# A third pair's first products put ahead of the first pair's half-tiles, and the last tile summed in other PSUM banks

### What is the reference?

```python
h = gelu(cond @ W0 + b0); h = gelu(h @ W1 + b1)
att = softmax(h @ W2 + b2)                       # 64 x 8
agg_w = einsum('bk,koi->boi', att, weight)       # a 64 x 64 mix for each batch
z0 = einsum('boi,bih->boh', agg_w, x) + (att @ bias_k)[:, :, None]
y = z0 @ weight.T + bias + (z0 @ A.T) @ B.T      # A, B of the batch's adapter, rank 16
out = x + y                                      # 64 x 64 x 1024
```

### What was edited?

Pair 2's P1 and P2 now run before the four half-tiles of pair 0. The half-tiles of pair 1 then stand singly behind P6, P7, P5 and P3 of pair 2, so the last of them comes ahead of P4, not after it. ScalarE and VectorE are put into the order that goes with it; pair 2's A22 is split early. On the queue, the sums of weights are written to DRAM ahead of the two loads of x, pair 3's raw x is asked for as soon as S2 and A22 of pair 2 are split, and `b_sel` of pair 1 and the stores of pair 0 follow it. The last tile's two halves are summed in `group_x`, not `out_ps`, and its first half's z is split in two parts, each after its own part of P4.

```diff
 # SyncE
-            sp.wait_ge(wn_summed, WN + 1)
-            for i in range(2):
-                load_x(i, i)
             sp.wait_ge(ws_hi_ready, 1)
             sp.wait_ge(ws_lo_ready, 1)
             for g, part in enumerate((ws_hi, ws_hi, ws_lo)):
                 sp.dma_start(ws_dram[g, :, :]...).then_inc(ws_out, 16)
+            for i in range(2):
+                load_x(i, i)
...
-            first_tile(1)
+            reload_blk(1)
+            sp.wait_ge(xs_lo_ready["S2"], split_by(PLAIN_PAIRS))
+            sp.wait_ge(xs_lo_ready["A22"], split_by(PLAIN_PAIRS))
+            load_raw(PLAIN_PAIRS + 1)
+            for i in range(2):
+                refill(1, i)
+                store(0, i)
+            reload_x(1, 0)
...
 # ScalarE, ahead of the loop over pairs
-            z11_high(1)
             z12_high(1)
+            z11_high(1)
+            copy_p1(PLAIN_PAIRS)
             blk_high(1, 0)
+            for i in (1, 0):
+                t_high(1, i)
...
 # VectorE, pair 2 (new order)
+                    z_low(1, "21", u[:, 2, :, :])
+                    z_low(1, "22", c22_raw[:])
+                    blk_low(1, 1)
+                    left_low(q, "S1")
+                    left_low(q, "S4")
+                    make_u2(q)
+                    add_x(1, 0, 0)
...
+                    make_c12(q)
+                    p_12(q)
+                    add_x(1, 1, 1)
+                    make_c21(q, 0)
+                    left_low(q + 1, "A12")
+                    make_c21(q, 1)
...
 # VectorE, last pair
                     make_c21(q, 0)
+                    z21_low_last(0)
                     make_c21(q, 1)
-                    z_low(q, "21", u[:, 2, :, :])
+                    z21_low_last(1)
...
 # TensorE
-            for i in range(2):
-                for h in range(NH):
-                    mix_z(0, i, h)
             def body(q):
                 products(q, "P1")
+                if is_pair(q, PLAIN_PAIRS):
+                    products(q, "P2")
+                    for i in range(2):
+                        for h in range(NH):
+                            mix_z(0, i, h)
+                    for i in (1, 0):
+                        mix_p(1, i)
+                    products(q, "P6")
+                    mix_z(1, 0, 0)
+                    products(q, "P7")
+                    mix_z(1, 0, 1)
+                    products(q, "P5")
+                    mix_z(1, 1, 0)
+                    products(q, "P3")
+                    mix_z(1, 1, 1)
+                    products(q, "P4")
+                    return
...
 # TensorE, mix_z
+                if very_last:
+                    result = group_x[:, h, :]
+                    pe.wait_ge(c12_made, q)
+                else:
+                    result = out_ps[h][:]
+                    if not (is_pair(q, 0) and i == 0):
+                        pe.wait_ge(half_added, half_by(q, i, h) - 2)
```

More of the change, by code:

```diff
@@ L320, in adaln_ffn @@
         z_lo_ready = {name: sem(f"z_lo_{name}") for name in QUADS}
+        last_hi_ready = sem("last_hi_ready")
+        last_lo_ready = sem("last_lo_ready")
         p_owned = sem("p_owned")
@@ L552, in first_tile @@
                 reload_x(q, 0)
-            def second_tile(q):
-                reload_x(q, 1)
-                refill(q, 1)
-            first_tile(1)
-            def body(q):
[L561 to L566, removed]
+            reload_blk(1)
[6 more added lines that the diff above has]
+            reload_x(1, 0)
+            def body(q):
+                if is_pair(q, PLAIN_PAIRS):
+                    reload_x(1, 1)
+                else:
+                    store(q - 2, 1)
+                    if not is_pair(q, LAST):
+                        sp.wait_ge(xs_lo_ready["A22"], split_by(q))
+                        load_raw(q + 1)
+                    reload_x(q - 1, 1)
+                    refill(q - 1, 1)
                 if not is_pair(q, LAST):
@@ L650, in z12_high @@
                 act.wait_ge(c12_made, q)
+                act.wait_ge(half_done, half_by(q - 1, 0, 1))
                 z_high("12", u[:, 0, :, :])
@@ L661, in z21_high, with z21_high_last @@
                 z_high("21", u[:, 2, :, :])
+            def z21_high_last(n):
+                act.wait_ge(c21_made, LAST * NPART + (n + 1 - NPART))
+                act.activation(quad(z_hi, "21")[:, n, :], u[:, 2, n, :], ACT.Copy).then_inc(last_hi_ready, 1)
             def blk_high(q, i):
@@ L772, in _ @@
             left_high_first("S3", 1, 0)
+            act.wait_ge(mix_summed, OG // 2)
+            left_high(PLAIN_PAIRS, "A22", None)
             act.wait_ge(plain_done, plain_by(1, 0, 1, 0))
@@ L779, in _ @@
             left_high_first("S2", 1, 1)
+            z12_high(1)
             z11_high(1)
-            z12_high(1)
+            copy_p1(PLAIN_PAIRS)
             blk_high(1, 0)
+            for i in (1, 0):
+                t_high(1, i)
             def body(q):
@@ L786, in body @@
                 z21_high(q - 1)
-                left_high(q, "A22", None if is_pair(q, PLAIN_PAIRS) else (q - 1, "P4"))
-                if is_pair(q, PLAIN_PAIRS):
-                    act.wait_ge(mix_summed, OG // 2)
+                if not is_pair(q, PLAIN_PAIRS):
+                    left_high(q, "A22", (q - 1, "P4"))
                 z22_high(q - 1)
                 blk_high(q - 1, 1)
-                copy_p1(q)
-                for i in (1, 0):
-                    t_high(q - 1, i)
+                if not is_pair(q, PLAIN_PAIRS):
+                    copy_p1(q)
+                    for i in (1, 0):
+                        t_high(q - 1, i)
                 left_high(q, "S1", (q, "P1"))
@@ L810, in body @@
                     t_high(q, 0)
-                    z21_high(q)
+                    act.wait_ge(half_done, half_by(q - 1, 1, 1))
+                    for n in range(NPART):
+                        z21_high_last(n)
             all_pairs(act, body)
@@ L929, in t_low, with z21_low_last, add_x @@
                                          in1=tile_ps[i][0:MISC, 0:P], op0=ALU.mult, op1=ALU.add).then_inc(t_lo_ready, 1)
-            def add_x(q, i, h):
+            def z21_low_last(n):
+                dve.wait_ge(last_hi_ready, n + 1)
+                dve.tensor_tensor(quad(z_lo, "21")[:, n, :], u[:, 2, n, :], quad(z_hi, "21")[:, n, :].bitcast(F32),
+                                  ALU.subtract).then_inc(last_lo_ready, 1)
+            def add_x(q, i, h, result=None):
                 dve.wait_ge(x_in[i], (q + 1) * 16)
                 dve.wait_ge(half_done, half_by(q, i, h))
-                dve.tensor_tensor(xo[:, i, HALVES[h]], out_ps[h][:], xo[:, i, HALVES[h]], ALU.add).then_inc(half_added, 1)
+                dve.tensor_tensor(xo[:, i, HALVES[h]], out_ps[h][:] if result is None else result, xo[:, i, HALVES[h]],
+                                  ALU.add).then_inc(half_added, 1)
             def make_masks():
@@ L1045, in _ @@
             left_low(PLAIN_PAIRS, "S3")
+            left_low(PLAIN_PAIRS, "A22")
             def p_12(q):
@@ L1058, in _ @@
             left_sum(PLAIN_PAIRS, "S4")
+            left_low(PLAIN_PAIRS, "S2")
             for h in range(NH):
                 add_x(0, 0, h)
+            z_low(1, "12", u[:, 0, :, :])
             z_low(1, "11", u[:, 1, :, :])
-            left_low(PLAIN_PAIRS, "S2")
-            z_low(1, "12", u[:, 0, :, :])
-            blk_low(1, 0)
+            make_c11(PLAIN_PAIRS)
             for h in range(NH):
                 add_x(0, 1, h)
+            blk_low(1, 0)
+            for i in (1, 0):
+                t_low(1, i)
             def body(q):
                 more = not is_pair(q, LAST)
+                if is_pair(q, PLAIN_PAIRS):
+                    z_low(1, "21", u[:, 2, :, :])
[5 more added lines that the diff above has]
+                    add_x(1, 0, 0)
+                    left_sum(q + 1, "S1")
+                    left_sum(q + 1, "S3")
+                    make_u3(q)
+                    add_x(1, 0, 1)
+                    z_low(q, "11", u[:, 1, :, :])
+                    blk_low(q, 0)
+                    left_low(q + 1, "S3")
+                    make_u4(q)
+                    make_c22(q)
+                    p_22(q)
+                    add_x(1, 1, 0)
+                    left_low(q + 1, "A11")
+                    left_sum(q + 1, "S2")
+                    make_c12(q)
[4 more added lines that the diff above has]
+                    make_c21(q, 1)
+                    z_low(q, "12", u[:, 0, :, :])
+                    left_low(q + 1, "S2")
+                    left_sum(q + 1, "S4")
+                    return
                 z_low(q - 1, "21", u[:, 2, :, :])
@@ L1116, in body @@
                     make_c21(q, 0)
+                    z21_low_last(0)
                     make_c21(q, 1)
-                    z_low(q, "21", u[:, 2, :, :])
-                    for i in range(2):
-                        for h in range(NH):
-                            add_x(q, i, h)
+                    z21_low_last(1)
```

(23 more changed lines are left out.)

### Where does the old version spend its time?

The page is one execution under the profiler, slowest core; times in us unless marked ns, Lnnn a source line. Parts: engine busy times, 40 slices in busy tenths (PEclk is TensorE's granted clock), DMA queues, the critical chain, the costliest instruction groups (busy, mean ns, idle before and its releaser), DMA issues.

```text
span 433.0 us, 9683 instructions
## 1 busy us (share of the span) xinstructions
PE 420.6 (97%) x3131; PEld 405.1 (94%) x3131; DVE 319.8 (74%) x604; ACT 159.7 (37%) x302; POOL 2.5 (1%) x12
## 2 busy tenths in 40 slices
PE   5999998999999999999999999999999999999996
PEld 4999996989999999999999999999999999999994
DVE  2897975578696886869687786868678686958665
ACT  4697944214141322424142332514233241413311
POOL 2000000000000000000000000000000000000000
PEclk8899998999999999999999999999999999999999
DMA  7998762855447474463738454463736446374455
GB/s 236 344 332 227 235 175 59 261 158 176 140 167 183 136 227 148 156 170 109 200 114 236 139 188 138 123 202 113 224 136 203 136 139 193 126 190 136 142 165 206
DMA packets 37535, 76.74 MB, mean 177 GB/s; under 512 B 15096, under 2 KB 17308, under 8 KB 37520
## 3 DMA queue, kind: packets, MB, share of 16 engines
q1 hardware_dynamic: 37520, 76.55, 57.7%
HBM read 57.76 MB, written 18.77 MB: 177 GB/s over the span
## 4 chain that ended last, share of the span: by engine, by line
PE 83%; DMA 9%; DVE 3%; ACT 2%; SPq 2%; issue 1%; DVEq 0%; ACTq 0%
PE group_a L1193 37%; PE group_x L1193 27%; PE out_ps L1221 9%; PE out_ps L1228 3%; DMA wn_sb<-in_w_rows 2%; PE group_a L1166 2%; DMA out<-xo 2%; DMA raw<-in_x_t 2%; PE group_x L1166 1%; DMA w_raw<-in_wa 1%; DMA ws_scratch<-ws_lo 1%; DMA b_sel<-ws_scratch 1%; PE t_ps L1210 1%; PE spare_ps L1210 1%; DVE xo L934 1%
## 5 line engine op out<-in xcount | busy, mean ns | idle before, releaser
L1193 PE MATMUL group_a<-wa_hi,xs 128*128 128x268 f32 x896 | 175.8, 287 | 0.0
L1193 PEld LDWEIGHTS group_a<-wa_hi,xs 128*128 128x128 f32 x896 | 143.4, 188 | 1.9
L1193 PE MATMUL group_x<-wa_hi,xs 128*128 128x268 f32 x672 | 132.5, 287 | 0.0
L1193 PE MATMUL group_a<-wa_lo,xs 128*128 128x268 f32 x448 | 128.2, 286 | 0.0
L1193 PEld LDWEIGHTS group_x<-wa_hi,xs 128*128 128x128 f32 x672 | 107.5, 188 | 0.7
L1193 PE MATMUL group_x<-wa_lo,xs 128*128 128x268 f32 x336 | 96.2, 286 | 0.0
L628 ACT ACTIVATE xs<-raw 128x512 fp32r<-128x512 f32 x84 | 52.5, 625 | 96.4 <-PE group_x L1193 58.7
L1193 PEld LDWEIGHTS group_a<-wa_lo,xs 128*128 128x128 f32 x448 | 84.5, 189 | 1.8
L1193 PEld LDWEIGHTS group_x<-wa_lo,xs 128*128 128x128 f32 x336 | 63.3, 188 | 0.7
L636 ACT ACTIVATE z_hi<-u 128x536 fp32r<-128x536 f32 x45 | 29.3, 654 | 93.2 <-PE out_ps L1228 82.3
L864 DVE TENSOR_TENSOR xs<-raw,xs 128x512 fp32r<-128x512 f32 x84 | 57.5, 684 | 1.4 <-ACT xs L628 1.4
(11 more groups left out here) (129 smaller groups left out, 453.0 us busy)
## 6 DMA issues: line engine op xcount, KB each, us to landing
xo<-in_x SPq DMA_DIRECT2D x32, 512.0 KB, 3.7
out<-xo SPq DMA_DIRECT2D x30, 512.0 KB, 2.7
b_sel<-up_scratch SPq DMA_DIRECT2D x64, 192.0 KB
raw<-in_x_t SPq DMA_DIRECT2D x36, 256.0 KB, 4.5
raw<-in_x_t SPq DMA_DIRECT2D x14, 512.0 KB, 5.4
w_raw<-in_wa SPq DMA_DIRECT2D x8, 536.0 KB, 7.7
wn_sb<-in_w_rows SPq DMA_DIRECT2D x8, 512.0 KB, 5.8
mix_scratch<-mix SPq DMA_DIRECT2D x1, 1024.0 KB, 7.2
```

Of the source, the lines that this page charges most:

```text
L1193: mm = pe.matmul(group[:, part, 0:PART], xs[:, place, x_part, own], w_part[:, c, cols], start=(c == 0 and k == 0), stop=(c == HK - 1 and k ...
```

### What were the times without the change?

| | |
|---|---|
| time, median of 3 runs (lowest to highest) | 435.18 us (434.07 to 435.46) |
| profiled execution, its own time / its span | 434.7 us / 433.0 us |
| mean granted TensorE clock | 0.988 |
| TensorE busy | 420.6 us, 97% |
| VectorE / ScalarE busy | 319.8 us, 74% / 159.7 us, 37% |
| one block product (24 matmuls) in the chain | 2.96 us |
| VectorE, split of 128x512 / add of x 128x512 | 684 ns / 684 ns |
| store of a tile / load of a tile of x, issue to landing | 2.7 us / 3.7 us |

### What happened to the run time?

Run time went down by 0.56%.

The changed kernel takes 432.75 us (median of 8 runs, 431.27 to 433.79) against 434.86 us for the kernel before on the same chip (8 runs, 433.14 to 436.46). The ratio is 0.9944, 95% interval 0.9919 to 0.9970: about 2.4 us faster by the ratio, 1.3 to 3.5 by the interval. The forecast was 4.7 us, 430.5 us; 432.75 lies 0.15 us above the upper end of its range.

What follows compares the result with a forecast made beforehand. TensorE, busy 97% of the span, was taken to bound the kernel. Passage 4.7 us won, 0.4 given back, end 0.4 won: 4.7 us in sum, so 430.5 us, range 429.2 to 432.6.

Steps and rivals of the forecast that it cites:

- The two stands for `b_sel`: At the passage from plain pairs to pair 2, TensorE's waits of 2.11 and 1.03 us for `b_sel` should vanish.
- The clock stays up behind them: Behind the first wait for `b_sel` the clock was granted at 0.52 for 3.40 us; without that wait, 1.6 us is won.
- The thin margins: In pair 2, up to P1 of pair 3, P6 waits for P1's copy and c21 may be late: 0.4 us given back.
- the copy of P1: In pair 2, P6 waits until P1 is copied out, a chain ending about when TensorE arrives; no separate size given.
- The end: At the last tile, other banks remove TensorE's wait for `add_x`; x may land late, so 0.4 of 0.79 us counted.
- The strongest way to slower: Pair 1's `b_sel` lands after P6, half clock follows, c21 and P1's copy late: about 436.1 us; chance of slower 0.03.

### Why the forecast had the direction and twice the gain

The changed kernel is some 2.4 us faster (ratio 0.9944), where 4.7 us were forecast. The main gain is in the passage, from the last plain product of pair 1 to P1 of pair 3, which took 33.84 us before and 31.29 after. It is short of the forecast because VectorE stands there behind two late transfers, one after the other, and so is late with sums that TensorE waits for; without the two waits the passage takes 28.94 us.

**The two stands for `b_sel` go (forecast: 2.11 and 1.03 us won).** They did. With P1 and P2 of pair 2 first, `b_sel` was there before the half-tiles wanted it, and the refill of pair 1 was there before its half-tiles: no wait for `b_sel` is left in the changed kernel's list. The forecast gave the first stand to P1 and P2 alone; the queue's new order also brought `b_sel` from 2.69 us behind the last plain product (2.00 in a second profile) to 1.37, and no run separates the two.

**The clock stays up behind them (forecast: 1.6 us won).** It did in the profiled execution: the granted clock is 1.00 through the whole passage of the changed kernel. But 1.6 us is not what every execution of the kernel before loses. In one profile the clock fell to 0.52 (the 1.2 GHz level) behind the first stand, in the other it held behind a first stand of 1.38 us and fell behind the second of 1.77 us, and 6 of 29 timed executions had a mean granted clock of 1.0, so no fall at all. The term was read off one execution. How often it is lost can be estimated from the means: 3.40 us at 0.52 take 0.004 off the mean of a span of 433 us, and a lower clock in the first 22 us, which the changed kernel's profile has as well (0.85 in the first 12 us, 0.83 in the next 10), takes off 0.008. By this estimate 17 of the 29 executions (means of 0.987, 0.988, 0.995 and 0.996) had a fall in mid-kernel, and their median is 435.3 us; the 12 others (0.991, 0.992 and 1.0) have 433.95. Of the changed kernel's eight executions one reads 0.996, and it is the slowest, 433.79 us. Where it comes, the fall thus costs about what was forecast, but it comes in only some three of five executions. The Trainium skill, page "TensorE: Matmul & The Clock Gate", section "What's actually happening", says that the number of slow matmuls at a kernel's start varies from run to run. It speaks of the start; the two profiles show such a difference between executions in mid-kernel.

**The thin margins give back 0.4 us. This is the step that failed.** They gave back 2.35 us: the passage takes 31.29 us, and 28.94 when VectorE and ScalarE do the same work in another order. The forecast looked at three places, the copy of P1 (no wait came of it), c21, a sum of VectorE's, ahead of P1 of pair 3 (TensorE waited 1.21 us for it) and `b_sel`; it did not see the wait of 0.80 us for another sum, u3, ahead of P3. And its reason, that VectorE has the passage's extra work to do, was wrong: not the amount of work, but two waits in line. The main cause of the small gain is that the new order asks for x of pair 1's first tile at 81.99 us, 4.93 us after the store that frees its place was issued, because the refill of the other tile and a second store went in between; the add that needs x stands ahead of u3 in VectorE's program, so VectorE idled 4.09 us. The load of pair 2's mix block, behind x on the same queue, is a second such wait. Moving the add alone behind u3 left the passage at 31.46 us, moving the block's split alone at 31.48, moving both brought it to 28.94 and the kernel to 430.37 us against 434.75 before it, close to the forecast's 4.7 us.

The Trainium skill, page "TensorE: Matmul & The Clock Gate", section "Architectural detail: the array is 16× 32×32, not 1× 128×128", says that VectorE's queue is strictly first in, first out. The trace agrees: VectorE idled from 82.90 to 86.99 us ahead of the add while the sum behind it was ready, for with the add moved that sum ran at 82.81. The Trainium skill, page "DMA: Bandwidth & Descriptors", section "Anatomy of one DMA — SWDGE (gpsimd) path", says that DMA engines do not wait on semaphores and that such a wait happens on the issuing engine before the transfer is handed over. The section is on GpSimd's transfers, and the queue here is SyncE's; its rows agree. The place of pair 2's mix block was free when VectorE had split the block before it, at 81.07 us, but its load was issued only at 85.42, behind the second load of x, which waited for the store issued at 81.56.

**The end wins 0.4 of 0.79 us. This is not settled.** The end is the stretch from the last pair's first half-tile. Between the changed kernel and the same with the old end, the traces differ by 0.74 us (7.54 against 8.28) and the medians by 0.44, with overlapping intervals of the ratios. The reason for halving it, x of the last tile, was sound: four of the five profiles with the new end have VectorE waiting 0.76 to 1.87 us for that load, and ends of 7.90 to 8.91 us, so in three of them nothing is left of the gain.

**The strongest way to slower** (`b_sel` late again, the clock down again, and 2 us more for late c21 and the copy of P1) came only in part: TensorE waits 1.2 us for c21 and 0.8 for u3, but the list of waits has neither `b_sel` nor the copy of P1, and the clock in the passage is 1.00.

Summed up: without the two waits in line the passage wins 4.9 us over the first profile (33.84 - 28.94), where 4.7 were forecast for the stands and the clock; the two waits take 2.35 back, where 0.4 was forecast, and 2.55 are left. That 4.9 lies so near to 4.7 is in part luck, since the first profile has the fall of the clock that some two of five executions do not have.

### What carries over to other kernels?

When a reorder moves TensorE's work earlier, follow every transfer on the queue to its new place, not only the one that was waited for: each engine that runs its program in order stops at the first instruction whose data is late, and that data may be of no use to TensorE at all. Two such waits in a row hide each other: taking either away moved nothing here (31.46 and 31.48 us in the passage against 31.29), taking both away won 2.35 us, so test them together before a cause is dismissed. Put work that TensorE needs ahead of work that waits for a transfer.

### What did the runs show of the hardware that was not expected?

- The clock's fall is not tied to one stand: TensorE stood 2.11 us in one execution and the granted clock fell to 0.52, stood 1.38 us at the same place in another and it stayed 1.00, then fell after 1.77 us elsewhere; in the profiles of two variants of the changed kernel, one with the add behind u3 and one with x asked for ahead of the second store, it stood 1.81 and 1.82 us, and the clock stayed 1.00.
- Of a load and a store of 512 KB put on the queue 0.4 us apart, the second took 5.0 us to land, whichever it was: x behind the store 4.98 us in the changed kernel, the store behind x 5.02 us with the two swapped (and 4.93 in the kernel before), against 3.7 and 2.7 us as medians. Swapping the two neighbours only handed the delay on: the kernel took 434.66 us, as much as before the change.
- The beginning, of which no change touched the first 55 us, ended between 66.03 and 67.13 us in eight profiles: 1.1 us, half of what was measured for the change.
